# Packed copies of the LSTM's strided inputs, made on GpSimd, for strides 3 and 4

## What was changed

From stride 3 on, POOL copies the columns of steps 1 and up into a tile of their own (Later), packed, once the hidden states of the stride before are there. PE waits for the copy and reads it in place of the strided columns. Step 0 still reads Hall.

```diff
+GATHER_FROM = 3
...
+        Later = [sb(f"Later{s}", [P, (SKIP - 1) * SB * N // SKIP]) for s in range(STREAMS)]
...
+        L_pool = [sem(f"Lpool{s}") for s in range(STREAMS)]
...
+        def gathered(s, p, st):
+            return shaped(Later[s][:, (st - 1) * width(p):], p)
+
+        def gathers_until(p, st):
+            return sum(q - 1 for q in range(GATHER_FROM, p)) + st
...
             by_clock({"zt": zt, "n5": n5, "g": gg, "n6": n6}, 0, [])
+
+            def gather(s, p):
+                g.wait_ge(L_dve[s]["h"], UNITS.index((p, 0)))
+                for st in range(1, p):
+                    g.tensor_copy(gathered(s, p, st), windows(s, p, st)).then_inc(L_pool[s], 1)
+
+            for p in range(GATHER_FROM, SKIP + 1):
+                for s in range(STREAMS):
+                    gather(s, p)
...
+                x = windows(s, p, st)
+                if p >= GATHER_FROM and st:
+                    pt.wait_ge(L_pool[s], gathers_until(p, st))
+                    x = gathered(s, p, st)
...
-                    m = mm(gi, Wih, windows(s, p, st), True, st == 0)
+                    m = mm(gi, Wih, x, True, st == 0)
```

## What the kernel has to compute

```python
h = relu(einsum('ts,bsh->bth', adj, x @ Wg0 + bg0))
h = relu(einsum('ts,bsh->bth', adj, h @ Wg1 + bg1))
for p in range(1, MAX_SKIP + 1):
    nw = Tv // p
    wins = h[:, :nw * p, :].reshape(Bv * nw, p, Hd)
    # step: g = x_t @ Wih.T + h @ Whh.T + bias; i, f, gg, o = split(g)
    #       c = sigmoid(f) * c + sigmoid(i) * tanh(gg); h = sigmoid(o) * tanh(c)
    last = _lstm_last(Wih[p-1], Whh[p-1], bih[p-1], bhh[p-1], wins)
    h = h.at[:, arange(nw) * p + (p-1), :].set(last)
```

## The kernel as it stood

| what | value |
|---|---|
| median of 3 runs | 646.59 us (646.29 to 646.86) |
| the profiled execution, its own time | 649.52 us |
| its span on the slowest core (core 4) | 647.5 us |
| spans of the 8 cores | 640.0 to 647.5 us |
| busy share of the span: PE, ACT, DVE, POOL | 88%, 70%, 62%, 36% |
| chain of waits, stride 3: PE line 1079, 64 records | from 600.77 us, 13.44 us |
| chain of waits, stride 4: PE line 1079, 96 records | from 617.25 us, 18.66 us |
| PE's granted clock, 600.7 to 617.2 and 617.2 to 636.0 us | 0.81, 0.76 |
| POOL busy, 600.7 to 636.0 us | 0.00 us |

### Its profile

The page is one execution under the profiler, slowest core; times in us unless marked ns, Lnnn a source line. Parts: engine busy times, 40 slices in busy tenths (PEclk is TensorE's granted clock), DMA queues, the critical chain, the costliest instruction groups (busy, mean ns, idle before and its releaser), DMA issues.

```text
span 647.5 us, 13998 instructions; the slowest of 8 cores (640.0 to 647.5 us)
## 1 busy us (share of the span) xinstructions
PE 572.3 (88%) x4438; PEld 454.9 (70%) x4438; DVE 402.6 (62%) x1662; ACT 453.2 (70%) x1211; POOL 230.0 (36%) x451
## 2 busy tenths in 40 slices
PE   5999899899999999999999999999763976899994
PEld 4899797677777777777777777777552434777993
DVE  4512644777777887877877877857544445834335
ACT  1443477888899898998998998998633924446552
POOL 1311543446445436436446446435431004110001
PEclk9999999999999999999999999999987896988877
DMA  7940000001001101101101101000000000000001
GB/s 194 328 134 2 0 3 2 19 16 34 21 16 33 29 7 34 35 3 33 34 1 34 35 1 34 2 2 3 2 1 0 0 1 0 2 0 2 0 1 32
DMA packets 14007, 18.27 MB, mean 28 GB/s; under 512 B 880, under 2 KB 10864, under 8 KB 13296
## 3 DMA queue, kind: packets, MB, share of 16 engines
q1 hardware_dynamic: 13936, 17.40, 9.4%
HBM read 16.87 MB, written 0.52 MB: 27 GB/s over the span
## 4 chain that ended last, share of the span: by engine, by line
PE 33%; ACT 25%; issue 9%; DVE 9%; POOL 2%; DVEq 0%; ACTq 0%; POOLq 0%
ACT Ex L633 14%; PE bank L1079 7%; PE bank L998 5%; PE bank L899 4%; PE bank L863 4%; ACT L670 3%; ACT hT L670 3%; ACT L673 3%; PE bank L982 2%; PE bank L885 2%; PE bank L886 2%; PE bank L908 1%; PE bank L940 1%; DVE bn L1231 1%; PE bank L938 1%
## 5 line engine op out<-in xcount | busy, mean ns | idle before, releaser
L1280 DVE CUSTOM_DVE_ANT_0 bank<-bank,MaskBias 128x256 f32<-128x256 f32 x256 | 101.3, 454 | 35.2 <-PE bank L899 35.2
L633 ACT ACTIVATE Ex<-bank,nmax 128x256 f32<-128x256 f32 x256 | 118.8, 482 | 4.3 <-DVE nmax L1280 4.3
L908 PE MATMUL bank<-ident,Ex 128*128 128x128 f32 x512 | 70.3, 276 | 12.7 <-ACT Ex L633 12.7
L494 POOL TENSOR_TENSOR rs<-ve,nhalf 128x2 f32<-128x2 f32 x104 | 74.2, 714 | 8.2
L908 PEld LDWEIGHTS bank<-ident,Ex 128*128 128x128 f32 x512 | 57.4, 141 | 20.9 <-ACT Ex L633 19.4
L646 ACT ACTIVATE PTs<-bank 128x512 f32<-128x512 f32 x128 | 66.5, 632 | 1.4 <-PE bank L803 1.4
L633 ACT ACTIVATION_READ_ACCUMULATOR Ex<-bank,nmax 128x1 f32 x256 | 55.3, 216 | 0.0
L493 POOL TENSOR_TENSOR ve<-mv,eps 128x2 f32<-128x2 f32 x104 | 20.6, 198 | 88.3 <-DVE mv L1234 87.3
L863 PE MATMUL bank<-AhT,Xn 128*128 128x256 f32 x128 | 36.8, 410 | 8.0 <-POOL Xn L542 8.0
L1079 PE MATMUL bank<-Hall,Wih 128*128 128x128 f32 (+3 forms) x144 | 40.1, 434 | 2.1 <-DVE Hall L1451 2.1
L504 POOL TENSOR_TENSOR rs<-ve,nhalf 128x2 f32<-128x2 f32 x32 | 22.2, 695 | 51.6 <-DVE ve L1256 51.6
(11 more groups left out here) (238 smaller groups left out, 1415.6 us busy)
## 6 DMA issues: line engine op xcount, KB each, us to landing
Tring<-in_xT SPq DMA_DIRECT2D x16, 256.0 KB, 3.1
Xring<-in_x SPq DMA_DIRECT2D x16, 256.0 KB, 4.3
Hall<-in_xT SPq DMA_DIRECT2D x1, 2048.0 KB, 18.5
weights<-in_weights SPq DMA_DIRECT2D x1, 1152.0 KB, 13.2
Hall<-in_xT SPq DMA_DIRECT2D x1, 1024.0 KB, 14.6
Wih<-in_L_gnn_WihT SPq DMA_DIRECT2D x1, 1024.0 KB, 20.6
Whh<-in_L_gnn_WhhT SPq DMA_DIRECT2D x1, 1024.0 KB, 23.9
Hall<-in_xT SPq DMA_DIRECT2D x1, 768.0 KB, 11.3
```

The costliest lines, as they stand in the source:

```text
L494: return g.tensor_tensor(out_, tmp, nhalf[:, 0:n_], ALU.pow)
L633: e = a.activation(Ex[h][:, j, :], Hd[h][:, j * N:(j + 1) * N], ACT.Exp, scale=-1.0, bias=nmax[:, h, j:j + 1], accum_out=rsum[par][:, h, j ...
L908: mm = pt.transpose(Hd[h][:, k * N + j * P:k * N + (j + 1) * P], Ex[h][:, j, k * P:(k + 1) * P], ident[:])
L1280: e = d.tensor_tensor_reduce(o, o, MaskBias[:, j, :], -1.0, LARGEST, ALU.add, ALU.min, nmax[:, h, j:j + 1])
```

## Timing with the edit

Change in run time: -0.99%.

| what | before | after |
|---|---|---|
| median of 4 runs each | 646.44 us (645.93 to 646.86) | 640.19 us (639.16 to 640.48) |
| ratio to the kernel before, 95% interval | | 0.9901 [0.9884, 0.9918] |
| the profiled execution, its own time | 649.52 us | 640.41 us |
| its span on the slowest core | 647.5 us (core 4) | 638.4 us (core 6) |
| LSTM, first Wih record to last transposes, core 6 | 55.35 us | 48.70 us |

The account below looks back on a forecast made before the run. PE was taken to bound strides 3 and 4 of the LSTM. Packed reads save 6.1 us at most, less 0.6 for ACT and 0.3 for the last cell: net about 5.2 us, giving 641.4 us, range 640.0 to 645.0.

Parts of the forecast that it names:

- PE bounds strides 3 and 4 before the change: LSTM, 600.8 to 635.9 us: the chain of waits stays on PE through 64 and 96 records, so its pitch is the time.
- The size of the excess: Strided against packed reads on PE: 0.43 us a step at stride 3, 0.73 at stride 4, 6.1 us at most.
- What comes back: Losses in the LSTM against the saving: 0.6 us for ACT and 0.3 us for DVE's last cell, net about 5.2 us.
- The first part: Stride 4: ACT needs about 2.08 us a turn against PE's 2.16, nearly becoming the bound; 0.6 us taken off.
- The second part: POOL's copies can slow the other stream's last cell on DVE, which is on the chain: 0.3 us.
- The rival: Semaphore waits before the x part's gates cost the 0.73 us; packing returns nothing, 647.2 us; chance of within 0.2%: 0.07.
- POOL in time: POOL is free; copies start with the hidden state releasing step 0, and step 1 follows at least 14 records later.

## Review

### Why the prediction was right, and where a term was off

**The main cause.** The change took 6.25 us (646.44 to 640.19, ratio 0.9901 [0.9884, 0.9918]) because PE reads strided float32 columns more slowly than packed ones, and PE bounded strides 3 and 4 of the LSTM. A step has eight records over Wih, here the x part, which reads the strided columns, and eight over Whh, the h part, which reads packed ones. At a granted clock of 1.00, the eight of the x part over every third or fourth column took 1.81 us; packed they take 1.15 us for 170 columns and 0.89 us for 128. With the copies made and waited for, but the strided columns read, the kernel took 646.65 us, ratio 1.0003 [0.9992, 1.0014]: nothing of the gain is left. With packed reads and no copies, the right inputs of these steps left out, it took 639.56 us, ratio 0.9889 [0.9862, 0.9916].

**PE bounds strides 3 and 4 before the change: right.** With copies for stride 4 alone the kernel took 642.88 us, and the LSTM 2.6 us more than with both, which is the excess of the four stride-3 steps, 4 x 0.65 us.

**The size of the excess, forecast as 4 x 0.43 + 6 x 0.73 = 6.1 us: too small.** The forecast took the packed pitch from the h parts of the slowest core, and that step failed. That core had a granted clock of 0.81, where packed records take 1.39 and 1.08 us. The strided ones took 1.79 to 1.83 us at 0.81 as at 1.00, so the difference depends on the clock: 0.65 and 0.91 us a step at 1.00, 8.1 us in all. Six of the eight cores before, and all of them after, had 1.00.

**What comes back, forecast as 0.9 us: it was 1.4.** The first part was ACT, forecast to be nearly the bound at stride 4 (2.08 against 2.16 us of PE), for 0.6 us. On cores at 1.00 it is the bound: a turn takes PE 1.79 us and the round from ACT's gates over DVE's cell to ACT's tanh 1.97 us, which showed as 0.8 us more between PE's last step and the last transposes. With the last operation of the cell left out in the later steps of stride 4, the turn fell to 1.79 us. The second part was a slower last cell beside the copies, for 0.3 us: it was 0.40 us between the two streams' first stride-4 records (two DVE operations at 0.53 in place of 0.34 us), and it was gone when the copies were moved behind that cell. A third was not in the forecast at all: the fall of the granted clock at the start of stride 4, told below. It cost more after the change than before, 0.2 us net.

**The sum.** 8.1 less 1.4 is 6.7, and the LSTM of core 6 did shrink by 6.65 us. The forecast had 6.1 less 0.9, 5.2 us. Both terms were too small, and their errors of 2.0 and 0.5 us cancelled in part, so it is partly luck that the forecast of 641.4 us lies only 1.2 us above the measured 640.19, just inside the low end of its range of 640.0 to 645.0. The measured time fell by 0.4 us less than this stretch of core 6; start times that differ by several us between cores and profiles leave that difference open.

**The rival, that the semaphore waits before each gate cost the time and not the stride: wrong.** Those waits are all still there in the changed kernel, with one for POOL besides, and its x part takes as long as its h part, 1.15 and 0.89 us. With the copies made and waited for but the strided columns read, it takes 1.81 us at stride 3 again.

**POOL in time: right, though its count was off.** The forecast had step 1 follow at least 14 records behind the release of the copies. For the first of the two streams it is 12 records with PE's wait for the second stream between them, 4.13 us at stride 4 (610.11 to 614.24), and for the second 22 records, 4.34 us (612.81 to 617.15). Three copies took 1.21 and 1.32 us, so PE never waited for one, not even when the first stream's started 2.4 us later.

### What to carry to other kernels

Compare the pitch of matmuls over strided and over packed columns of the same size, on a core at full granted clock: if the strided ones are slower and PE bounds the stretch, a packed copy on an idle engine pays, and what it pays is the excess of each record. Then ask which round is next, since time freed beyond it is not had: here the round over ACT and DVE ties with the faster PE at stride 3 (2.31 us a turn) and is 0.18 us a turn longer at stride 4. And place the copies where nothing on the chain runs beside them: three copies beside two DVE operations cost 0.40 us.

### What the runs showed of the hardware

**The price of a strided read goes by the columns passed over.** Per record, at a clock of 1.00: 170 columns of every third and 128 of every fourth both took 0.226 us, 256 of every second 0.228, 170 of every second 0.152, 128 of every second 0.114; packed 256, 170 and 128 took 0.215, 0.144 and 0.112. All five strided ones fit 0.44 us per 1,000 columns passed over. Every second column costs 2 to 6% more than packed, every third 57%, every fourth 100%. The Trainium skill ("Advanced Engine Details and Errata", section "SBUF Cachelines") has 16-byte cachelines, of which an access pattern has to hit each at least twice to run at full speed: four float32 a line, so every second column meets this and every fourth does not, and the trace agrees for both, with 2 to 6% and 100% over the packed time.

**This price did not follow the granted clock.** Eight strided records took 1.79 to 1.83 us at 0.81 and at 1.00, while packed ones of 128 columns went from 1.08 to 0.89 us.

**The granted clock falls at the start of stride 4 in some kernels and not in others.** The windows of core 6 before and after, and of core 2 with the copies moved behind both hidden states (PE's granted clock is the third figure from the end):

```profile
613.50:616.00 2.50, 2.50 (x11) 2.40 (x12) 1.05 (x4) 1.83 (x6) 0.00 (x0) 0.81 0.00 0
616.00:618.50 2.50, 2.50 (x13) 2.50 (x13) 0.09 (x1) 1.00 (x3) 0.00 (x0) 0.51 0.03 7
```
```profile
612.80:615.30 2.50, 2.49 (x12) 2.49 (x13) 1.06 (x4) 1.87 (x6) 1.32 (x3) 0.58 0.00 0
615.30:617.80 2.50, 2.50 (x18) 2.50 (x18) 0.36 (x3) 1.14 (x4) 0.00 (x0) 0.74 0.03 7
```
```profile
610.20:612.70 2.50, 2.45 (x16) 2.36 (x16) 1.02 (x4) 1.91 (x7) 2.38 (x6) 1.00 0.01 3
612.70:615.20 2.50, 2.50 (x25) 2.50 (x24) 1.00 (x4) 1.50 (x6) 0.07 (x1) 1.00 0.02 7
```

For some microseconds the clock goes down to 0.5, the 1.2 GHz level, and the first packed x part takes 1.68 us. This happened on all eight cores before, after, with the copies made but unread, with copies for stride 4 alone and with the cell shortened. It happened on no core with packed reads and no copies, with every second column read, or with the copies moved. Where the clock stayed at the 2.4 GHz level, stride 4 took 15.3 us and not 16.3 from the second stream's first record to the last transposes, so the fall costs the changed kernel 1.0 us.

PE's idle time just before does not decide it alone. At 1.00 the clock fell after 1.1 us of idle time in the changed kernel and after 0.77 in the kernel before, and did not after 0.76 with every second column read or after 0.7 with the copies moved. On cores 4 and 5, at 0.81, it fell after 0.65 us in the kernel before and did not after 0.64 with the copies moved. In each kernel where it fell after 0.77 us or less, PE had read every third column through stride 3, and in each where it did not, packed or every second column. No run changes those reads and the idle time one by one, and the cause is left open.
